# Post-norm transformer layer on 8 cores: variance plus epsilon and negative mean by tensor_reduce instead of tensor_scalar

**Profile.** The page is one execution under the profiler, slowest core; times in us unless marked ns, Lnnn a source line. Parts: engine busy times, 40 slices in busy tenths (PEclk is TensorE's granted clock), DMA queues, the critical chain, the costliest instruction groups (busy, mean ns, idle before and its releaser), DMA issues.

```text
span 264.8 us, 5892 instructions; the slowest of 8 cores (260.2 to 264.8 us)
## 1 busy us (share of the span) xinstructions
PE 245.6 (93%) x2267; PEld 184.3 (70%) x2267; DVE 199.5 (75%) x377; ACT 150.6 (57%) x259; POOL 142.1 (54%) x242
## 2 busy tenths in 40 slices
PE   7858799979999999989999999899999999999991
PEld 2647577737557565557684696896869599999990
DVE  2337998638768857989868699987967428898985
ACT  4320175758377675945687744557587736535650
POOL 5551043314123454525375551865878949997895
PEclk9975559996699999999999999999999999999998
DMA  5969019361061483141362071001211121211112
GB/s 153 263 250 318 8 17 336 130 204 44 6 248 51 119 289 115 66 179 50 121 245 64 24 265 45 24 4 45 79 37 53 46 84 42 80 40 39 44 42 79
DMA packets 21128, 28.78 MB, mean 109 GB/s; under 512 B 4062, under 2 KB 11230, under 8 KB 20958
## 3 DMA queue, kind: packets, MB, share of 16 engines
q1 hardware_dynamic: 20908, 27.35, 30.8%
q0 software_dynamic: 192, 1.05, 1.7%
HBM read 11.09 MB, written 2.24 MB: 50 GB/s over the span
## 4 chain that ended last, share of the span: by engine, by line
PE 70%; DVE 13%; DMA 8%; SPq 4%; ACT 3%; issue 1%; POOL 0%; POOLq 0%; DVEq 0%; ACTq 0%
PE pair L308 70%; DVE row_max L308 7%; DMA k_rows<-staged_lo 5%; SPq L308 3%; DMA probs<-L_attn_Wqkv 1%; DMA attn<-pv_t 1%; DVE stats L308 1%; DVE h_fulls L308 1%; DVE var L308 1%; ACT probs L308 1%; DVE results L308 1%; DVE xt_lo L308 1%; DVE staged_lo L308 1%; ACT v_ones L308 0%; ACT staged_hi L308 0%
## 5 line engine op out<-in xcount | busy, mean ns | idle before, releaser
L308 DVE TENSOR_REDUCE row_max<-pair 128x2 f32<-128x1024 f32 (+2 forms) x80 | 94.9, 1216 | 16.4 <-PE pair L308 16.1
L308 ACT ACTIVATE probs<-pair 128x1024 f32<-128x1024 f32 x80 | 79.3, 1022 | 30.2 <-PE pair L308 30.0
L308 POOL TENSOR_SCALAR_AFFINE_SELECT probs<-probs 128x256 f32<-128x256 f32 (+1 forms) x112 | 49.4, 461 | 82.2 <-ACT probs L308 81.7
L308 PE MATMUL pair<-k_rows,q_rows 63*128 63x128 f32 (+3 forms) x256 | 42.6, 401 | 7.1 <-DVE row_max L308 3.1
L308 DVE SCALAR_TENSOR_TENSOR h_fulls<-h_fulls,pair 128x256 f32<-128x256 f32 x96 | 39.1, 418 | 7.0 <-ACT h_fulls L308 5.0
L308 PE MATMUL pair<-probs,v_ones 128*32 128x128 f32 (+3 forms) x512 | 40.9, 442 | 0.7 <-ACT probs L308 0.4
L308 POOL TENSOR_TENSOR h_lo<-h_fulls,h_hi 128x256 fp32r<-128x256 f32 x48 | 34.5, 742 | 12.5 <-ACT h_hi L308 12.2
L308 PEld LDWEIGHTS pair<-k_rows,q_rows 63*128 63x128 f32 x256 | 25.4, 221 | 22.5 <-issue 7.0
L308 PE MATMUL pair<-q_rows,k_rows 64*128 64x128 f32 (+3 forms) x256 | 38.8, 382 | 1.4 <-DVE row_max L308 1.1
L308 ACT ACTIVATE h_fulls<-pair 128x256 f32<-128x256 f32 x48 | 18.1, 382 | 24.0 <-PE pair L308 22.3
L308 PEld LDWEIGHTS pair<-q_rows,k_rows 64*128 64x128 f32 x256 | 22.3, 202 | 10.8 <-issue 3.8
(11 more groups left out here) (78 smaller groups left out, 395.4 us busy)
## 6 DMA issues: line engine op xcount, KB each, us to landing
q_rows<-staged_hi SPq DMA_DIRECT2D x16, 256.0 KB, 2.5
k_rows<-staged_hi SPq DMA_DIRECT2D x16, 256.0 KB, 2.6
xt_sb<-x_turned SPq DMA_DIRECT2D x8, 256.0 KB, 3.2
q_rows<-staged_lo SPq DMA_DIRECT2D x8, 256.0 KB, 2.7
k_rows<-staged_lo SPq DMA_DIRECT2D x8, 256.0 KB, 3.6
attn<-pv_t SPq DMA_DIRECT2D x16, 128.0 KB
recips<-recip_bounce SPq DMA_DIRECT2D x8, 256.0 KB
x<-x SPq DMA_DIRECT2D x4, 512.0 KB, 4.3
```

Source lines behind the costliest of these rows:

```text
L308: made = issue(*args, **kw)
```

**Starting point.**

| What | Value |
|---|---|
| Time, 3 runs | 267.09 us median, 266.02 to 267.33 |
| Profiled execution | 266.41 us; span of its slowest core 264.8 us |
| TensorE matmuls busy | 245.6 us (93%) |
| VectorE busy | 199.5 us (75%), 377 instructions |
| ScalarE busy | 150.6 us (57%) |
| GpSimd busy | 142.1 us (54%) |
| Chain that ended last | PE 70%, DVE 13%, DMA 8% |
| Idle of GpSimd's rstd, behind DVE var | 4.5 us, 3 times |

**Computes.**

```python
def _layernorm(x, axis=-1, eps=1e-05):
    m = jnp.mean(x, axis=axis, keepdims=True)
    v = jnp.var(x, axis=axis, keepdims=True)
    return (x - m) / jnp.sqrt(v + eps)
...
def reference(L0_attn_x, L0_attn_Wqkv, L0_attn_Wout, L0_ffn_w_gate, L0_ffn_w_up, L0_ffn_w_down):
...
    x = L0_attn_x
    x = _layernorm(x + _L0_attn_ref(x, L0_attn_Wqkv, L0_attn_Wout), axis=-1)
    x = _layernorm(x + _L0_ffn_ref(x, L0_ffn_w_gate, L0_ffn_w_up, L0_ffn_w_down), axis=-1)
    return x
```

**Modification.** The moments tiles get a third column per block, which is filled once with epsilon, ahead of VectorE's list. Mean and variance stay in columns 0 and 1. Variance plus epsilon is a tensor_reduce that adds columns 1 and 2; the negative mean is a tensor_reduce over the single column 0 with `negate=True`. The variant at the end changes its variance in the same way.

```diff
--- before.py
+++ after.py
@@ -374,8 +374,8 @@
 
         x1 = [sb(f"x1_{i}", [P, blocks, dim]) for i in range(2)]
         x1t_hi, x1t_lo = sb("x1t_hi", [P, kd, tokens], F32R), sb("x1t_lo", [P, kd, tokens], F32R)
-        stats1, moments1 = sb("stats1", [P, blocks, 6]), sb("moments1", [P, blocks, 2])
-        stats2, moments2 = sb("stats2", [P, 2, 6]), [sb(f"moments2_{i}", [P, 2, 2]) for i in range(2)]
+        stats1, moments1 = sb("stats1", [P, blocks, 6]), sb("moments1", [P, blocks, 3])
+        stats2, moments2 = sb("stats2", [P, 2, 6]), [sb(f"moments2_{i}", [P, 2, 3]) for i in range(2)]
         var1, mean1, rstd1 = (sb(name, [P, blocks]) for name in ("var1", "mean1", "rstd1"))
         var2, mean2, rstd2 = ([sb(f"{name}_{i}", [P, 2]) for i in range(2)] for name in ("var2", "mean2", "rstd2"))
         h_fulls = sb("h_fulls", [P, H_BUFFERS, half_tokens])
@@ -401,7 +401,7 @@
         s_qk_in = [sem(f"s_qk_in{parity}") for parity in range(2)]
         s_reset = [sem(f"s_reset{i}") for i in range(2)]
         s_ones, s_split_late_w, s_split_w_hi = sem("s_ones"), sem("s_split_late_w"), sem("s_split_w_hi")
-        s_warm = sem("s_warm")
+        s_warm, s_eps = sem("s_warm"), sem("s_eps")
         s_x, s_x1_in = [sem(f"s_x{c}") for c in range(kd)], [sem(f"s_x1_in{i}") for i in range(2)]
         s_gathered = [[sem(f"s_gathered{i}{side}") for side in range(2)] for i in range(2)]
         s_max_stored = [[sem(f"s_max_stored{i}{g}") for g in range(2)] for i in range(2)]
@@ -885,6 +885,8 @@
             e = Once(vector)
             silu_halves = 0
             vector.memset(warm_rows[:, :], 0.0).then_inc(s_warm, 1)
+            for moments in (moments1, *moments2):
+                vector.memset(moments[:, :, 2], EPS).then_inc(s_eps, 1)
             for step in order:
                 kind, key = step[0], step[1:]
                 if kind == "split_lo":
@@ -950,11 +952,12 @@
                     made.then_inc(s_stats1, 1)
                     e.wait_ge(s_stats1, n_stats1[step])
                     for t in range(t0, t0 + 2):
-                        made = e.ride(vector.bn_aggr, moments1[:, t, :], stats1[:, t, :])
+                        made = e.ride(vector.bn_aggr, moments1[:, t, 0:2], stats1[:, t, :])
                     made.then_inc(s_moments1, 1)
+                    e.wait_ge(s_eps, 3)
                     e.wait_ge(s_moments1, n_stats1[step])
-                    e.ride(vector.tensor_scalar, var1[:, t0:t0 + 2], moments1[:, t0:t0 + 2, 1], EPS, 1.0, ALU.add, ALU.mult).then_inc(s_var1, 1)
-                    e.ride(vector.tensor_scalar, mean1[:, t0:t0 + 2], moments1[:, t0:t0 + 2, 0], -1.0, 0.0, ALU.mult, ALU.add).then_inc(s_mean1, 1)
+                    e.ride(vector.tensor_reduce, var1[:, t0:t0 + 2], moments1[:, t0:t0 + 2, 1:3], AX.X, ALU.add).then_inc(s_var1, 1)
+                    e.ride(vector.tensor_reduce, mean1[:, t0:t0 + 2], moments1[:, t0:t0 + 2, 0:1], AX.X, ALU.add, negate=True).then_inc(s_mean1, 1)
 
                 elif kind == "silu":
 
@@ -990,11 +993,12 @@
                     made.then_inc(s_stats2, 1)
                     e.wait_ge(s_stats2, n_stats2[step])
                     for t in range(2):
-                        made = e.ride(vector.bn_aggr, moments2[part][:, t, :], stats2[:, t, :])
+                        made = e.ride(vector.bn_aggr, moments2[part][:, t, 0:2], stats2[:, t, :])
                     made.then_inc(s_moments2, 1)
+                    e.wait_ge(s_eps, 3)
                     e.wait_ge(s_moments2, n_stats2[step])
-                    e.ride(vector.tensor_scalar, var2[part][:, :], moments2[part][:, :, 1], EPS, 1.0, ALU.add, ALU.mult).then_inc(s_var2, 1)
-                    e.ride(vector.tensor_scalar, mean2[part][:, :], moments2[part][:, :, 0], -1.0, 0.0, ALU.mult, ALU.add).then_inc(s_mean2, 1)
+                    e.ride(vector.tensor_reduce, var2[part][:, :], moments2[part][:, :, 1:3], AX.X, ALU.add).then_inc(s_var2, 1)
+                    e.ride(vector.tensor_reduce, mean2[part][:, :], moments2[part][:, :, 0:1], AX.X, ALU.add, negate=True).then_inc(s_mean2, 1)
 
                 elif kind == "last_stats":
 
@@ -1006,7 +1010,7 @@
                                                            x1[b % 2][:, part * 2 + t, :], ALU.mult, ALU.add)
 
                     def with_eps(t):
-                        return e.ride(vector.tensor_scalar, var[:, t:t + 1], moments[:, t, 1:2], EPS, 1.0, ALU.add, ALU.mult)
+                        return e.ride(vector.tensor_reduce, var[:, t:t + 1], moments[:, t:t + 1, 1:3], AX.X, ALU.add)
 
                     e.wait_ge(s_work, n_work["down", b, part])
                     e.wait_ge(s_result_out[part], 16 * b)
@@ -1016,13 +1020,13 @@
                     e.ride(vector.bn_stats, stats2[:, 0, :], halves[:, 0, :]).then_inc(s_last, 1)
                     add(1).then_inc(s_last, 1)
                     e.wait_ge(s_last, 2)
-                    e.ride(vector.bn_aggr, moments[:, 0, :], stats2[:, 0, :]).then_inc(s_last, 1)
+                    e.ride(vector.bn_aggr, moments[:, 0, 0:2], stats2[:, 0, :]).then_inc(s_last, 1)
                     e.wait_ge(s_last, 3)
                     e.ride(vector.bn_stats, stats2[:, 1, :], halves[:, 1, :]).then_inc(s_last, 1)
                     e.wait_ge(s_last, 4)
                     with_eps(0).then_inc(s_last_var, 1)
                     e.wait_ge(s_last, 5)
-                    e.ride(vector.bn_aggr, moments[:, 1, :], stats2[:, 1, :]).then_inc(s_last, 1)
+                    e.ride(vector.bn_aggr, moments[:, 1, 0:2], stats2[:, 1, :]).then_inc(s_last, 1)
                     e.wait_ge(s_last, 6)
                     with_eps(1).then_inc(s_last_var, 1)
```

**Forecast.** It took TensorE as the bound, its matmuls busy 245.6 of 264.8 us. 267.09 - 1.1 + 0.05 gave 266.0, and with some gain lost again 266.2 us, 8 in 10 between 264.8 and 267.6 us.

**After the run.** Faster: a run takes 0.71% less time than it did.

The kernel took 264.54 us (median of 13 runs, 263.29 to 266.85) against 266.44 us before (median of 13 runs, 264.9 to 268.4). The ratio is 0.9929, 95% interval 0.9902 to 0.9957: 1.9 us faster, with 1.1 to 2.6 us inside the interval. More runs had also moved the time before, from the 267.09 us of the first three to 266.44 us.

The account below looks back on a forecast made before the run.

Parts of the forecast that it names:

- that part of the gain would be lost again: At later waits some of TensorE's gain would be lost again, taking the forecast from 266.0 to 266.2 us.
- That the tiny operations were stretched by waiting for GpSimd, and that tensor_reduce would not be: Variance (396 ns) and mean (199 ns) seemed to wait for GpSimd; small reduces average 168 ns beside a busy GpSimd.
- That a tensor_reduce would take 168 ns, so that VectorE would save about 3.9 us: The two groups of fifteen cost 5.9 + 3.0 us; thirty reduces at 0.168 us make 5.0 us.
- That only the idle time of TensorE behind the stretched operations could be had, at most 1.1 us: Between 155 and 192 us TensorE idled behind late row maxima for only 0.80 and 0.29 us, capping its gain there.
- The base: The time before the change from which the forecast subtracted its gain, 267.09 us.
- That the one-element variance at the end would lose 0.05 us: In the last stretch the one-element variance would go from 144 to about 168 ns, under 0.05 us lost.

**Why the prediction was wrong.**

The direction and the mechanism were right; the size was not, and one step, that part of the gain would be lost again, failed. The forecast was 0.9 us off a base of 267.09 us, to 266.2 us; measured were 1.9 us, from 266.44 to 264.54 us (ratio 0.9929, 0.9902 to 0.9957), and in a second measurement a ratio of 0.9937 (0.9903 to 0.9971).

**The main cause.** A tensor_scalar of two elements waited for GpSimd's products, norms, low parts and masks (though not for its power -0.5, see the last section) and so took up to 1234 ns on the slowest core, and at a few places the row maximum behind it kept a PSUM pair, which the next matmuls were to write, from TensorE. The tensor_reduce takes 157 and 146 ns beside the same GpSimd work. TensorE's idle time between 160 and 200 us fell from 0.92 us (mean of 8 cores; 1.25 us on the slowest) to nothing. With 0.95 us of VectorE time put back at each of two steps and everything else of the change kept, the idle time was 0.80 us and the kernel took as long as before (265.87 against 265.93 us, ratio 1.0003, 0.9976 to 1.0030). With the third column and the fills alone it took as long as before too (1.0002, 0.9968 to 1.0036).

The Trainium skill, page "SBUF — State Buffer", section "Who interferes with whom", says that VectorE's tensor_scalar can take a pair of SBUF ports that it shares with GpSimd, so that whichever comes second is blocked until the first is through, and that tensor_reduce on trn2 never contends. The trace agrees: a variance issued 0.07 us after a GpSimd product of 1.28 us took 1.23 us, and the tensor_reduce never took over 163 ns on any core. The same section has the first one hold the ports for its whole instruction; beside the power -0.5 this was not so by the profile's spans, and there the measurement decides.

Point by point:

- *That the tiny operations were stretched by waiting for GpSimd, and that tensor_reduce would not be:* right. Changing the variance alone stretched the untouched operation behind it: the negative mean rose from 199 to 339 ns.
- *That a tensor_reduce would take 168 ns, so that VectorE would save about 3.9 us:* right in size. They took 157 and 146 ns, and VectorE's busy time fell by 3.8 us (199.5 to 195.7 us).
- *That only the idle time of TensorE behind the stretched operations could be had, at most 1.1 us:* right in kind, 0.15 us too small. That sum took two gaps, 0.80 and 0.29 us, and left out a third of 0.16 us at 192.2 us, where TensorE waited for another VectorE operation than a row maximum. Counted as 40 us less the busy time of the stretch, the idle was 1.25 us on the same core (0.45 to 1.34 us over the cores), and all of it went.
- *That some of it, 0.16 us in the forecast, would be lost again at later waits:* this step failed. On cores at full clock, the way from the first statistics of sequence 1 to the last statistics took 96.22 us before and 95.30 us after, 0.92 us less: as much as the idle time on average, so nothing was lost again. On the slowest core it was 96.53 us before, 1.2 us more than after.
- *The base:* 267.09 us was the median of three runs; thirteen gave 266.44 us. 0.65 us of the miss of 1.66 us (266.2 against 264.54 us) is that. The third gap, the loss that didn't come and the last variance make another 0.36 us; the remaining 0.65 us is gain that the traces don't show.
- *That the one-element variance at the end would lose 0.05 us:* it didn't; it went from 144 to 147 ns.

What the runs don't settle: the traces account for 0.9 us on the average core and up to 1.3 us on the slowest ones, against a median gain of 1.9 us. A gain of 1.25 us, 0.47% of 266.44 us, lies in both intervals. In the second measurement the mean span of all eight cores fell by 1.0 us (262.47 to 261.43 us, standard error 0.3 us), which is near the 0.92 us of the traces, and that of the slowest core by 1.5 us. So most of the excess is in the slowest core; that it is chance is likely but not shown. Nor did the times order the partial kernels: the change in two steps alone took away 0.73 us of idle, yet its ratio was 0.9997 (0.9964 to 1.0029), wide enough for a gain of 0.9 us.

**Why both operations had to change.** Summed over a core (mean of 8), variance and mean took 8.74 us of VectorE before, 7.75 us with the variance alone changed, 8.14 us with the mean alone, 4.83 us with both. The two savings alone add up to 1.6 us, the joint one is 3.9 us: one of two adjacent operations that both wait hides the wait of the other.

**What to carry to other kernels.**

A tiny VectorE operation whose longest duration is many times its shortest, as 1234 and 136 ns here, may be waiting inside itself; look at shortest, median and longest, and at what GpSimd runs at that moment, before the mean. Change all neighbours that share the weakness at once, since the wait moves to the next one. To bound what an engine off the limit can give back, sum the bound engine's idle time over the whole stretch on every core: the mean (0.92 us here) is the forecast for the average core, and the spread (0.45 to 1.34 us) says how far the slowest one, which sets the time, can be from it. Take the base from more than three runs when the change is worth less than 1%.

**What the runs showed of the hardware that was not expected.**

- The waiting depends on what GpSimd runs. Beside its power -0.5 (the tile rstd) a tensor_scalar of two elements did not wait: all 16 that ran wholly inside one, over the 8 cores of the kernel before, took 160 to 170 ns. On its slowest core (start us, duration us, engine, line, operation, output<-input):

```profile
230.02 0.71 POOL L308 TENSOR_TENSOR rstd<-var,minus_half 128x2 f32<-128x2 f32 x1
230.46 0.17 DVE L308 TENSOR_SCALAR var<-moments 128x2 f32<-128x2 f32 x1
230.54 0.16 DVE L308 TENSOR_SCALAR mean<-moments 128x2 f32<-128x2 f32 x1
```

The Trainium skill, page "VectorE: DVE Perf Modes", section "What auto-detection actually checks", gives the mode that uses both ports to an operation with a single source and the destination in SBUF whose outermost dimension larger than one is even or equal. The variance with its two elements meets this and yet passed here, so the mode alone doesn't decide; why it passes beside the power is open. The last variance, of one element, took 0.15 us beside the same power, which therefore says nothing about the number of elements.

- In the profiled execution after the change, cores 0 to 3 had a granted clock of 0.96 to 0.97 between 200 and 240 us, with TensorE busy all the while, and took 96.0 to 96.2 us for the way on which cores 4 to 7, at 1.00, took 95.3 us. The second profile of the same kernel had 95.2 to 95.3 us on all eight.

- The slowest core after, at 264.4 us, looks hardly better than the 264.8 us before, though it was at full clock on that way and took 95.3 us for it against 96.5 us. It had reached the way's start later, at 165.4 us against 164.6 us: what happens before it (160.0 to 164.6 us over the cores before the change) differs by more than the change gives.
